# Subtractions read an operand from PSUM, and the repeated rows of the first tile are made in one stretch

## The chip, the cores and the metric

One Trainium2 chip, all 8 cores, each with an eighth of the batch; nothing is exchanged between them. The metric is the device time in microseconds of the slowest core.

## What is computed

```python
def _cin_layer(x0, hidden, W, b, n_fields, h_prev):
    Wr = W.reshape(W.shape[0], n_fields, h_prev)
    z = jnp.einsum('ofh,bef,beh->boe', Wr, x0, hidden) + b[:, None]
    return jax.nn.relu(z)
x0 = jnp.transpose(x, (0, 2, 1))                 # x: (512, 64, 32)
z1 = _cin_layer(x0, x0, W1, b1, F, F)            # W1: (128, 64*64)
direct1, nxt = (z1[:, :H1, :], z1[:, H1:, :])
hidden1 = jnp.transpose(nxt, (0, 2, 1))
z2 = _cin_layer(x0, hidden1, W2, b2, F, H1)      # W2: (64, 64*64)
out = jnp.concatenate([direct1, z2], axis=1)
return jnp.sum(out, axis=-1)                     # (512, 128)
```

Both layers are sums over all pairs of 64 fields. In layer 1 both factors are x, so a pair (f, h) and its mirror (h, f) share one product, and their two weights are added first; the squares x_f * x_f are a term of their own.

## The kernel before

A core has 2048 columns (batch times embedding), cut into four tiles of 512. Partitions carry pairs of fields. For a tile, `V` (kept in the two PSUM banks `Vp`) and `R` (eight blocks of 512 columns in SBUF, rows of x shifted by 4 partitions a block) give the products of layer 1: an instruction of VectorE multiplies one block of `R` with both banks of `Vp` (128 x 1024). There are eight such products in a tile. A "whole" one goes to TensorE in float32 (`z`, `w1_whole`, line 897: four matmul records of 512 columns). A "split" one is cut into a rounded high part, made by ScalarE (line 479, `x1_hi`), and the rest, `x - x_hi`, made by GpSimd (line 783, `x1_lo`), and goes to TensorE as four "high" matmuls (its two blocks of weights, each as high and as low part, line 906) and two "low" ones (line 915). Tile 0 has whole products only but two, tile 1 has four of each kind, tiles 2 and 3 split ones only. The squares go the split way too: ScalarE writes the square twice, as float32 to `squares` and rounded to `sq_hi` (line 462), and VectorE makes `sq_lo = squares - sq_hi` (`low_squares`, line 625); then two matmuls (lines 923, 924).

Layer 2 multiplies `R` with the hidden rows of layer 1. ScalarE takes the sum out of PSUM with bias and ReLU (`take_hidden`, line 500, to `hid`). For tile 0, `h_parts` holds the hidden rows as high part (line 509) and low part (`low_hidden`, VectorE, line 719, `hid - h_parts`), and four matmuls with a 0/1 matrix (`repeat_h`, line 865) repeat them over the partitions, into `acc2` and three banks `Hp`; for the other tiles a DMA repeats them (line 530) and ScalarE turns them into `Hp` (line 553). Six "turned" products per tile of 128 x 2048 (VectorE, line 708) and four "direct" ones of 128 x 1024 (GpSimd, line 805) feed TensorE (line 950, eight and four matmul records). At the end come `take_z2`, `join_z2`, `relu_z2` and `sum_rows` (lines 563, 738, 568, 744).

The start is special. The first tile's `R` and `V` are not loaded but made on the chip: x (64 rows) is split into a rounded part (ScalarE, line 431) and the rest (VectorE, line 640), and matmuls with a 0/1 matrix (`select`, loaded as float16 by line 571 and converted in line 635) repeat its rows: `repeat_r(n)` for blocks 1 to 7 (line 837), into one of three banks of `Hp` in turn, from which ScalarE copies it to `R` (`copy_r`, line 436), and `repeat_v` (line 845). Before them stand 11 matmuls on zeros (line 828). The weights of layer 1 come in nine parts (line 388); `w1 sum` adds the mirrored weights (line 610), `w1 high` rounds them (ScalarE, line 471) and `w1 low` subtracts (GpSimd, line 617).

The order of the work is written out by hand: `PE_ORDER`, `DVE_ORDER`, `ACT_ORDER` and `POOL_ORDER` list (what, tile, number), every engine does its list in that order, and semaphores join them. SP's queue issues the loads in a fixed order; `PACE` makes a load wait until a named product is made (`x_made`, `z_made`). Rings limit how far an engine runs ahead: three products `x1`, five `x1_hi` and `x1_lo`, three `z`, four `zp`. So VectorE may make the split product number s only when GpSimd has done the low part number s - 3.

Of the kernel before, what the change touches and what calls it, by code (L numbers as in the profile page):

```python
# [59 lines left out]
H_REPEATED = [0]  # L60
PACE = {
    ('w1', 6): ('whole', 0, 0),
    ('w1', 7): ('whole', 0, 1),
    ('w1', 8): ('whole', 0, 3),
    ('v', 1): ('whole', 0, 3),
    ('r', 1, 0): ('whole', 0, 2),
    ('r', 1, 1): ('split', 0, 6),
    ('r', 1, 2): ('split', 0, 5),
    ('r', 1, 3): ('whole', 0, 7),
    ('r', 1, 4): ('whole', 0, 4),  # L70
    ('w2', 1): ('whole', 0, 4),
    ('w2', 0): ('split', 1, 4),
    ('v', 2): ('split', 1, 5),
    ('r', 2, 0): ('split', 1, 5),
    ('r', 2, 1): ('whole', 1, 0),
    ('r', 2, 2): ('turned', 0, 5),
# [13 lines left out]
    ("repeat h", 0, 3), ("low", 1, 4), ("repeat h", 0, 1), ("squares", 1, 0), ("whole", 1, 7), ("whole", 1, 0),  # L90
    ("turned", 0, 5), ("direct", 0, 3), ("turned", 0, 2), ("turned", 0, 6), ("direct", 0, 0), ("direct", 0, 1),
    ("direct", 0, 2), ("high", 1, 5), ("high", 1, 6), ("low", 1, 5), ("low", 1, 6), ("turned", 0, 3), ("high", 2, 2),
    ("high", 2, 3), ("low", 2, 2), ("low", 2, 3), ("high", 2, 1), ("high", 2, 4), ("squares", 2, 0), ("high", 2, 7),
    ("low", 2, 1), ("low", 2, 4), ("low", 2, 7), ("turned", 0, 7), ("turned", 0, 4), ("direct", 1, 1),
# [926 lines left out]
```

## Time and profile before

| what | us |
|---|---|
| three runs | 128.35, 135.49, 127.84; median 128.35 |
| the profiled execution, its own time | 127.8 |
| its span, slowest core (core 2; the cores 124.4 to 125.5) | 125.5 |
| outside the span | 2.3 |
| busy on core 2: TensorE, VectorE, GpSimd, ScalarE | 116.9, 107.2, 102.4, 74.5 |

The span is from a core's first instruction to its last. A matmul record's end is modelled and lasts beyond the start of the next one, so TensorE's work is counted here by the distance from start to start of matmuls that stand close together. In a timeline, a row with "x3" is three instructions, and its duration is that of all three together.

### The profile page before, as it was taken

What the parts mean: (1) busy time and instruction counts of PE and PEld (TensorE: products, weight loads), DVE (VectorE), ACT (ScalarE), POOL (GpSimd) and SP (SyncE); (2) the same over time, 40 slices, a digit from 0 to 9 for tenths busy, and PEclk for the clock granted to TensorE, in tenths of its full rate; (3) what the DMA queues carried; (4) which work ended last, traced back from release to release, by engine and by line L of the source; (5) the groups of instructions that cost most, each with busy time, mean ns of one, the idle gap of its engine ahead of it and who ended that gap; (6) DMA issues with size and microseconds to landing.
All of it is one profiled execution on the core that took longest, in us unless ns stands there. A gap on an engine that the chain in (4) does not pass through costs nothing.

```text
span 125.0 us, 1412 instructions; the slowest of 8 cores (124.4 to 125.5 us)
## 1 busy us (share of the span) xinstructions
PE 117.5 (94%) x461; PEld 55.1 (44%) x461; DVE 107.0 (86%) x79; ACT 74.4 (60%) x114; POOL 102.2 (82%) x58
## 2 busy tenths in 40 slices
PE   6999999999799999999999999999999999999960
PEld 2465436646332245765333284585336633333310
DVE  0389995999999999999999999779999906999923
ACT  4278869792329527399999125999951229902022
POOL 0057999999999999499999999799999999991000
PEclk9999999999999999999999999999999999999996
DMA  4699999857156800349900000300000030000000
GB/s 78 202 277 201 219 215 294 287 168 182 75 168 83 338 4 0 84 57 236 367 19 0 0 0 0 84 0 0 5 0 0 0 84 0 0 0 0 0 8 3
DMA packets 6966, 11.68 MB, mean 93 GB/s; under 512 B 1264, under 2 KB 1776, under 8 KB 6960
## 3 DMA queue, kind: packets, MB, share of 16 engines
q1 hardware_dynamic: 6336, 10.72, 31.7%
q10 hardware_dynamic: 624, 0.88, 3.4%
q8 instruction: 3, 0.05, 0.2%
q14 instruction: 3, 0.02, 0.1%
HBM read 10.78 MB, written 0.03 MB: 87 GB/s over the span
## 4 chain that ended last, share of the span: by engine, by line
PE 43%; DVE 26%; ACT 12%; issue 10%; DMA 4%; POOL 1%; SPq 1%; DVEq 0%; ACTq 0%; POOLq 0%
PE acc L950 27%; DVE z L708 10%; PE acc L906 10%; DVE x L666 7%; ACT Hp L553 4%; PE acc L915 4%; DMA zp<-w_pairs 4%; DVE z L666 3%; DVE sq_lo L625 3%; ACT Vp L450 2%; DVE h_parts L719 2%; ACT R L436 2%; ACT w_hi L471 2%; PE acc L897 1%; ACT x_hi L479 1%
## 5 line engine op out<-in xcount | busy, mean ns | idle before, releaser
L708 DVE TENSOR_TENSOR z<-Hp,R 128x2048 f32<-128x2048 f32 x24 | 54.0, 2282 | 6.2 <-ACT Hp L553 6.1
L783 POOL TENSOR_TENSOR x_lo<-x,x_hi 128x1024 fp32r<-128x1024 f32 x22 | 53.5, 2469 | 2.5 <-ACT x_hi L479 2.5
L950 PE MATMUL acc<-z,w_sb 128*64 128x512 f32 x192 | 44.3, 596 | 0.3 <-DVE z L708 0.3
L805 POOL TENSOR_TENSOR zp<-Hd,R 128x1024 f32<-128x1024 f32 x16 | 38.0, 2411 | 0.0
L479 ACT ACTIVATE x_hi<-x 128x1024 fp32r<-128x1024 f32 x22 | 23.0, 1055 | 12.1 <-DVE x L666 10.5
L666 DVE TENSOR_TENSOR x<-Vp,R 128x1024 f32<-128x1024 f32 x22 | 26.1, 1213 | 1.6 <-ACT Vp L450 1.5
L950 PEld LDWEIGHTS acc<-z,w_sb 128*64 128x64 f32 x192 | 13.0, 136 | 27.6 <-issue 23.3
L906 PE MATMUL acc<-x_hi,w_hi 128*128 128x512 f32 x44 | 18.3, 415 | 0.5 <-ACT x_hi L479 0.3
L553 ACT ACTIVATE Hp<-Hd 32x512 f32<-32x512 f32 (+1 forms) x30 | 17.8, 594 | 1.5 <-DMA Hd<-hid 1.0
L897 PE MATMUL acc<-z,w_whole 128*128 128x512 f32 x38 | 17.6, 597 | 0.3 <-POOL w_whole L610 0.2
L906 PE MATMUL acc<-x_hi,w_lo 128*128 128x512 f32 x44 | 17.4, 396 | 0.0
L950 PE MATMUL acc<-zp,w_sb 128*64 128x512 f32 x64 | 15.4, 592 | 0.0
L617 POOL TENSOR_TENSOR w_lo<-w_whole,w_hi 128x256 fp32r<-128x256 f32 (+1 forms) x9 | 6.4, 720 | 8.0 <-ACT w_hi L471 7.9
L915 PE MATMUL acc<-x_lo,w_hi 128*128 128x512 f32 x44 | 12.1, 397 | 0.0
L906 PEld LDWEIGHTS acc<-x_hi,w_hi 128*128 128x128 f32 x44 | 8.3, 188 | 6.2 <-issue 3.6
L666 DVE TENSOR_TENSOR z<-Vp,R 128x1024 f32<-128x1024 f32 x9 | 10.8, 1214 | 0.0
L897 PEld LDWEIGHTS acc<-z,w_whole 128*128 128x128 f32 x38 | 7.0, 189 | 8.7 <-issue 6.9
L915 PEld LDWEIGHTS acc<-x_lo,w_hi 128*128 128x128 f32 x44 | 8.1, 188 | 2.8 <-POOL x_lo L783 1.0
L906 PEld LDWEIGHTS acc<-x_hi,w_lo 128*128 128x128 f32 x44 | 8.3, 188 | 1.9 <-issue 0.2
L950 PEld LDWEIGHTS acc<-zp,w_sb 128*64 128x64 f32 x64 | 4.6, 137 | 9.1 <-issue 8.5
L450 ACT ACTIVATE Vp<-V 32x512 f32<-32x512 f32 x12 | 7.1, 593 | 0.1
L568 ACT ACTIVATE rows<-joined,b_sb 64x512 f32<-64x512 f32 (+1 forms) x5 | 3.1, 629 | 5.5 <-DVE joined L738 5.4
(49 smaller groups left out, 73.4 us busy)
## 6 DMA issues: line engine op xcount, KB each, us to landing
R<-turned SPq DMA_DIRECT2D x3, 1024.0 KB, 8.2
R<-turned SPq DMA_DIRECT2D x5, 512.0 KB, 5.9
zp<-w_pairs SPq DMA_DIRECT2D x7, 256.0 KB, 5.1
w_sb<-w SPq DMA_DIRECT2D x2, 512.0 KB, 5.2
...
```

Of the source, the lines that this page charges most:

```text
L450: last = nc.scalar.activation(Vp[to:to + 32, 1, 0:w], v_of(t)[q:q + 32], ACT.Copy)
L479: nc.scalar.activation(x1_hi[:, s % PART_RING, :], x1[:, s % X_RING, :], ACT.Copy).then_inc(hi_made, 1)
L553: last = nc.scalar.activation(Hp[to:to + size, c - 1, 0:w], Hd[q:q + size, t % H_SLOTS, 0:w], ACT.Copy)
L617: builder.tensor_tensor(w1_lo[:, some, :], w1_whole[:, some, :], w1_hi[:, some, :].bitcast(f32), ALU.subtract).then_inc(w1_split[part], 1)
L666: return nc.vector.tensor_tensor(to.rearrange("p (n c w) -> p n c w", c=NC1, w=w), Vp[:, :, 0:w].unsqueeze(1).to_broadcast(shape), r_of(t) ...
L708: nc.vector.tensor_tensor(z[:, place % Z_RING, :].rearrange("p (n w) -> p n w", w=w), Hp[:, c - 1, 0:w].unsqueeze(1).to_broadcast([128, kg ...
L783: nc.gpsimd.tensor_tensor(x1_lo[:, s % PART_RING, :], x1[:, s % X_RING, :], x1_hi[:, s % PART_RING, :].bitcast(f32), ALU.subtract).then_in ...
L805: nc.gpsimd.tensor_tensor(zp[:, place % ZP_RING, :].rearrange("p (n w) -> p n w", w=w), Hd[:, t % H_SLOTS, 0:w].unsqueeze(1).to_broadcast( ...
L897: last = nc.tensor.matmul(acc[:, 0:w], w1_whole[:, k, :], z[:, place % Z_RING, n * w:(n + 1) * w], start=first and n == 0, stop=final and ...
L906: last = nc.tensor.matmul(acc[:, 0:w], w1_part[:, k, :], x1_hi[:, s % PART_RING, n * w:(n + 1) * w], start=first and n == 0 and w1_part is ...
L915: last = nc.tensor.matmul(acc[:, 0:w], w1_hi[:, k, :], x1_lo[:, s % PART_RING, n * w:(n + 1) * w], start=False, stop=final and k == ks[-1])
L950: last = nc.tensor.matmul(acc2[half * O2:(half + 1) * O2, t % 2, 0:w], w2_sb[:, j * kg + n, :], group[:, n * w:(n + 1) * w], start=first a ...
```

## The change

1. Operands in PSUM: the float32 square goes to a bank of `acc2` in place of the tile `squares` in SBUF, after the rounded one, and tile 0's hidden rows go to a bank of `Hp` in place of `hid`. `low_squares` and `low_hidden` read them there. New waits keep the banks apart (`repeat_h` waits for `sq_low_made[0]` and `[1]`, layer 2 of tiles 1 and 2 for `sq_low_made[t + 1]`, the square of tile 2 for tile 0's hidden rows, that of tile 3 for `joined_ready`, `take_hidden(0)` for `r_copied`).
2. The 0/1 matrix is loaded with 64 rows in place of 128; VectorE converts it for partitions 64 to 127, GpSimd for 0 to 63.
3. x is rounded in two halves of 256 columns, by ScalarE and by VectorE.
4. `repeat_r` goes through four banks (three of `Hp`, then `acc1`), and the seven of them stand together, ahead of the first product on TensorE; ScalarE's first `copy r` stands ahead of its first `w1 high`; the first `w1 sum` moves from VectorE to GpSimd.
5. All four orders and `PACE` are written anew. Tile 1 has five split products and three whole ones (before: four and four).

```diff
+R_BANKS = NC2
 PACE = {
-    ('r', 1, 3): ('whole', 0, 7),
+    ('r', 1, 3): ('whole', 0, 4),
...
+        def squares_of(t):
+            return acc2[:, 1 if t == 2 else 0, 0:WIDTHS[t]]
+        def hidden_of(t):
+            return Hp[64:128, 0, 0:WIDTHS[t]] if t == 0 else hid[64:128, 0:WIDTHS[t]]
+        def r_bank(place):
+            return Hp[:, place % R_BANKS, 0:WIDTHS[0]] if place % R_BANKS < NC2 - 1 else acc1[:, 0:WIDTHS[0]]
...
-                nc.scalar.activation(x_parts[0:F], x_first, ACT.Copy).then_inc(x_high, 1)
+                nc.scalar.activation(x_parts[0:F, 0:W // 2], x_first[:, 0:W // 2], ACT.Copy).then_inc(x_high, 1)
...
-                for to in (squares, sq_hi):
-                    nc.scalar.activation(to[:, 0:WIDTHS[t]], v, ACT.Square).then_inc(sq_made, 1)
+                nc.scalar.activation(sq_hi[:, 0:WIDTHS[t]], v, ACT.Square).then_inc(sq_made, 1)
...
+                nc.scalar.activation(squares_of(t), v, ACT.Square).then_inc(sq_made, 1)
...
-            builder.tensor_tensor(sq_lo[:, 0:w], squares[:, 0:w], sq_hi[:, 0:w].bitcast(f32),
+            builder.tensor_tensor(sq_lo[:, 0:w], squares_of(t), sq_hi[:, 0:w].bitcast(f32),
...
+            def split_x_high():
+                dve.wait_ge(x_loaded, 16)
+                nc.vector.tensor_copy(x_parts[0:F, W // 2:W], x_first[:, W // 2:W]).then_inc(x_high_second, 1)
...
-                nc.vector.tensor_tensor(h_parts[0:64, 0:w], hid[64:128, 0:w], h_parts[64:128, 0:w].bitcast(f32),
+                nc.vector.tensor_tensor(h_parts[0:64, 0:w], hidden_of(t), h_parts[64:128, 0:w].bitcast(f32),
...
+            def convert_selection():
+                pool.wait_ge(selection_loaded, 16)
+                nc.gpsimd.tensor_copy(select[0:F], select_half).then_inc(select_ready_second, 1)
+                pool.wait_ge(select_ready_second, 1)
...
-                if place >= NC2 - 1:
-                    pe.wait_ge(r_copied, place - (NC2 - 1) + 1)
+                if place >= R_BANKS:
+                    pe.wait_ge(r_copied, place - R_BANKS + 1)
...
-                    pe.wait_ge(sq_made, 2)
+                    pe.wait_ge(sq_low_made[0], 1)
+                    pe.wait_ge(sq_low_made[1], 1)
```

TensorE at the start of the program, from the last `repeat_v` (into `acc`) to the whole products of tile 0 (line 897; 946 in the changed kernel); before:

```order
L845 MATMUL acc<-x_hi,select_rounded 128x512
L837 MATMUL Hp<-x_hi,select_rounded 128x512
L889 MATMUL acc<-z,w_whole 128x512
L837 MATMUL Hp<-x_hi,select_rounded 128x512
L897 MATMUL acc<-z,w_whole 128x512
L837 MATMUL Hp<-x_hi,select_rounded 128x512
L897 MATMUL acc<-z,w_whole 128x512 x2
L837 MATMUL Hp<-x_hi,select_rounded 128x512
L897 MATMUL acc<-z,w_whole 128x512 x8
```

and now:

```order
L890 MATMUL acc<-x_hi,select_rounded 128x512
L881 MATMUL acc<-x_hi,select_rounded 128x512
L881 MATMUL Hp<-x_hi,select_rounded 128x512 x3
L938 MATMUL acc<-z,w_whole 128x512
L946 MATMUL acc<-z,w_whole 128x512 x11
L972 MATMUL acc<-sq_hi,w_sq_parts 128x512
```

The repeats that stood between the products (line 837) are four in a row now (line 881), the first of them into `acc` (the bank `acc1`).

VectorE from the last products of tile 0 to the low part of tile 0's hidden rows (`h_parts`); `z` is a whole product, `x` a split one, `sq_lo` the squares' low part, `w_sq_turn` and `w_sq_parts` the squares' weights; the first piece is before, the second now.

```order
L666 TENSOR_TENSOR x<-Vp,R 128x1024 x2
L666 TENSOR_TENSOR z<-Vp,R 128x1024
L725 TENSOR_SCALAR w_sq_turn<-w_sq,parity_sb 128x128
L729 SCALAR_TENSOR_TENSOR w_sq_parts<-w_sq_hi,parity_sb,w_sq_turn 128x128
L666 TENSOR_TENSOR z<-Vp,R 128x1024
L625 TENSOR_TENSOR sq_lo<-squares,sq_hi 128x512
L666 TENSOR_TENSOR x<-Vp,R 128x1024
L666 TENSOR_TENSOR z<-Vp,R 128x1024
L666 TENSOR_TENSOR x<-Vp,R 128x1024
L666 TENSOR_TENSOR z<-Vp,R 128x1024
L666 TENSOR_TENSOR x<-Vp,R 128x1024
L719 TENSOR_TENSOR h_parts<-hid,h_parts 64x512
```
```order
L637 TENSOR_TENSOR w_whole<-zp 128x256
L652 TENSOR_TENSOR sq_lo<-acc,sq_hi 128x512
L699 TENSOR_TENSOR x<-Vp,R 128x1024 x2
L699 TENSOR_TENSOR z<-Vp,R 128x1024 x3
L758 TENSOR_SCALAR w_sq_turn<-w_sq,parity_sb 128x128
L762 SCALAR_TENSOR_TENSOR w_sq_parts<-w_sq_hi,parity_sb,w_sq_turn 128x128
L699 TENSOR_TENSOR x<-Vp,R 128x1024 x2
L699 TENSOR_TENSOR z<-Vp,R 128x1024
L699 TENSOR_TENSOR x<-Vp,R 128x1024
L699 TENSOR_TENSOR z<-Vp,R 128x1024
L699 TENSOR_TENSOR x<-Vp,R 128x1024
L752 TENSOR_TENSOR h_parts<-Hp,h_parts 64x512
```

`sq_lo` of tile 0 stood last before tile 1's products and stands ahead of tile 0's split products now, with `acc` in place of `squares`; the squares' weights stand behind tile 0's last product; tile 1 has one more split product by then.

GpSimd from the weights' low parts (`w_lo`) over the low parts of the products (`x_lo`) to the direct products (`zp`) of tile 0; the first piece is before, the second now.

```order
L617 TENSOR_TENSOR w_lo<-w_whole,w_hi 128x256
L610 TENSOR_TENSOR w_whole<-zp 128x256 x2
L617 TENSOR_TENSOR w_lo<-w_whole,w_hi 128x256
L783 TENSOR_TENSOR x_lo<-x,x_hi 128x1024
L617 TENSOR_TENSOR w_lo<-w_whole,w_hi 128x256
L783 TENSOR_TENSOR x_lo<-x,x_hi 128x1024
L617 TENSOR_TENSOR w_lo<-w_whole,w_hi 128x256 x2
L783 TENSOR_TENSOR x_lo<-x,x_hi 128x1024 x3
L805 TENSOR_TENSOR zp<-Hd,R 128x1024 x4
```
```order
L644 TENSOR_TENSOR w_lo<-w_whole,w_hi 128x256
L637 TENSOR_TENSOR w_whole<-zp 128x256
L644 TENSOR_TENSOR w_lo<-w_whole,w_hi 128x256 x3
L818 TENSOR_TENSOR x_lo<-x,x_hi 128x1024 x6
L846 TENSOR_TENSOR zp<-Hd,R 128x1024 x4
```

The two low parts of tile 0 stood among the weights and stand behind all of them now, and six low parts in a row, not five in three pieces, lie ahead of the first direct product.

## Rows read from the trace of the kernel before

**Rows 1.** Windows of core 2; layer 1 of tile 0 ends at 24.04, tile 3's at 99.74.

```profile
core 2: us, PE busy (x) PEld busy (x) DVE busy (x) ACT busy (x) POOL busy (x), PEclk, DMA share, GB/s
24.04:70.47 46.43, 44.89 (x179) 20.96 (x179) 45.72 (x31) 30.96 (x44) 44.74 (x20) 1.00 0.44 127
70.47:99.74 29.27, 29.03 (x126) 16.34 (x128) 27.59 (x18) 16.88 (x22) 28.39 (x13) 1.00 0.04 10
```

**Rows 2.** The chain that ended last: start, us, what.

```profile
98.34 1.40 PE acc L915 x6
99.74 21.63 PE acc L950 x100
```

**Rows 3.** Groups by form: VectorE's subtractions, and a product that reads PSUM.

```profile
L625 DVE TENSOR_TENSOR sq_lo<-squares,sq_hi 128x512 fp32r<-128x512 f32 x4 | 6.2, 1558 | 0.0
L719 DVE TENSOR_TENSOR h_parts<-hid,h_parts 64x512 fp32r<-64x512 f32 x1 | 2.3, 2254 | 0.0
L674 DVE TENSOR_TENSOR z<-Vp,R 128x512 f32<-128x512 f32 x2 | 1.3, 686 | 0.0
L640 DVE TENSOR_TENSOR x_hi<-V,x_hi 64x512 fp32r<-64x512 f32 x1 | 0.7, 685 | 0.8 <-ACT x_hi L431 0.8
```

**Rows 4.** Lines 783, 805, 666: ns min/median/max; loads of `R`: us to landing.

```profile
L783 POOL TENSOR_TENSOR x_lo<-x,x_hi x22: 2362/2404/2869, 17.3 to 94.8; 128x1024 fp32r<-128x1024 f32 x22
L805 POOL TENSOR_TENSOR zp<-Hd,R x16: 2362/2384/2822, 32.1 to 111.1; 128x1024 f32<-128x1024 f32 x16
L666 DVE TENSOR_TENSOR x<-Vp,R x22: 1208/1215/1225, 12.6 to 92.4; 128x1024 f32<-128x1024 f32 x22
DMA to landing us min/median/max: 3.5/6.2/11.4
```

**Rows 5.** Timeline of the start: start, us, engine, what [idle before <-releaser].

```profile
4.58 0.40 PEld L828 LDWEIGHTS acc<-warm 128*128 128x128 bf16 x2 [0.28 <-issue]
5.23 0.19 PEld L837 LDWEIGHTS Hp<-x_hi,select_rounded 128*128 128x128 f32 x1 [0.25 <-issue]
6.46 0.29 DVE L610 TENSOR_TENSOR w_whole<-zp 128x128 f32<-128x128 f32 x1 [1.34 <-DMA zp<-w_pairs]
7.00 1.55 ACT L436 ACTIVATE R<-Hp 128x512 f32<-128x512 f32 x3
12.55 2.36 DVE L666 TENSOR_TENSOR x<-Vp,R 128x1024 f32<-128x1024 f32 x2 [0.65 <-ACT R L436]
15.96 0.82 DVE L725 TENSOR_SCALAR w_sq_turn<-w_sq,parity_sb 128x128 f32<-128x128 f32 x1
17.45 1.21 DVE L666 TENSOR_TENSOR z<-Vp,R 128x1024 f32<-128x1024 f32 x1
21.84 1.23 DVE L666 TENSOR_TENSOR x<-Vp,R 128x1024 f32<-128x1024 f32 x1 [1.54 <-ACT Vp L450]
```

**Rows 6.** Timeline of GpSimd: its first sum of weights, and two runs of low parts.

```profile
8.91 0.46 POOL L610 TENSOR_TENSOR w_whole<-zp 128x128 f32<-128x128 f32 x1 [1.21 <-DMA zp<-w_pairs]
...
19.71 1.18 POOL L617 TENSOR_TENSOR w_lo<-w_whole,w_hi 128x256 fp32r<-128x256 f32 x1
...
23.21 1.43 POOL L617 TENSOR_TENSOR w_lo<-w_whole,w_hi 128x256 fp32r<-128x256 f32 x2
```

**Rows 7.** Timeline 30 to 70: runs of equal instructions, and the third `sq_lo`.

```profile
33.32 3.60 PE L897 MATMUL acc<-z,w_whole 128*128 128x512 f32 x8
...
37.08 4.47 DVE L708 TENSOR_TENSOR z<-Hp,R 128x2048 f32<-128x2048 f32 x2
...
41.47 2.34 DVE L666 TENSOR_TENSOR x<-Vp,R 128x1024 f32<-128x1024 f32 x2
...
41.85 9.43 POOL L783 TENSOR_TENSOR x_lo<-x,x_hi 128x1024 fp32r<-128x1024 f32 x4
...
54.85 1.08 DVE L625 TENSOR_TENSOR sq_lo<-squares,sq_hi 128x512 fp32r<-128x512 f32 x1
```

**Rows 8.** Timeline of the tail: VectorE's products of tile 3.

```profile
104.76 8.89 DVE L708 TENSOR_TENSOR z<-Hp,R 128x2048 f32<-128x2048 f32 x4 [3.97 <-ACT Hp L553]
```

More of the change, by code:

```diff
@@ L90 @@
[L90 to L94, printed above, removed]
@@ L100 @@
[L100 to L103 removed]
+    ("repeat v", 0, 2), ("repeat r", 0, 4), ("repeat r", 0, 5), ("repeat r", 0, 6), ("repeat r", 0, 7),
+    ("first half", 0, 0), ("whole", 0, 0), ("whole", 0, 2), ("whole", 0, 1), ("whole", 0, 3), ("whole", 0, 7),
@@ L104 @@
+    ("turned", 3, 3), ("turned", 3, 6),
 ]
 DVE_ORDER = [
-    ("selection", 0, 0), ("split x", 0, 0), ("w1 sum", 0, 0), ("first half", 0, 0), ("whole", 0, 0), ("whole", 0, 1),
-    ("whole", 0, 3), ("w1 sum", 0, 3), ("whole", 0, 2), ("split", 0, 6), ("split", 0, 5), ("whole", 0, 7),
-    ("squares weights", 0, 0), ("whole", 0, 4), ("squares low", 0, 0), ("split", 1, 3), ("whole", 1, 2),
-    ("split", 1, 4), ("whole", 1, 1), ("split", 1, 5), ("hidden low", 0, 0), ("whole", 1, 7), ("squares low", 1, 0),
@@ L118 @@
[L118 to L121 removed]
+    ("selection", 0, 0), ("split x high", 0, 0), ("split x", 0, 0), ("first half", 0, 0), ("whole", 0, 0),
@@ new lines @@
+    ("whole", 0, 2), ("whole", 0, 1), ("w1 sum", 0, 3), ("squares low", 0, 0), ("split", 0, 5), ("split", 0, 6),
+    ("whole", 0, 3), ("whole", 0, 7), ("whole", 0, 4), ("squares weights", 0, 0), ("split", 1, 0), ("split", 1, 5),
+    ("whole", 1, 2), ("split", 1, 4), ("whole", 1, 7), ("split", 1, 6), ("hidden low", 0, 0), ("squares low", 1, 0),
+    ("split", 1, 1), ("whole", 1, 3), ("turned", 0, 2), ("turned", 0, 3), ("split", 2, 3), ("split", 2, 2),
+    ("squares low", 2, 0), ("turned", 0, 5), ("turned", 0, 6), ("turned", 0, 4), ("split", 2, 4), ("turned", 0, 7),
@@ L140 @@
-    ("relu z2", 3, 1),
+    ("split x", 0, 0), ("copy r", 0, 1), ("w1 high", 0, 0), ("copy r", 0, 2), ("copy r", 0, 3), ("square", 0, 0),
+    ("w1 high", 0, 1), ("w1 high", 0, 2), ("copy r", 0, 4), ("copy r", 0, 5), ("copy r", 0, 6), ("w1 high", 0, 3),
+    ("w1 high", 0, 4), ("copy r", 0, 7), ("w1 high", 0, 5), ("high", 0, 5), ("w1 high", 0, 6), ("high", 0, 6),
+    ("w1 high", 0, 7), ("squares weights high", 0, 0), ("w1 high", 0, 8), ("copy v", 1, 0), ("square", 1, 0),
+    ("high", 1, 0), ("high", 1, 5), ("take direct", 0, 0), ("take hidden", 0, 0), ("high", 1, 4),
@@ L760, in _ @@
                     split_x()
+                if what == "split x high":
+                    split_x_high()
                 if what == "hidden low":
```

137 lines of the change are left out of this document (76 added, 61 removed).

## The prediction

> **What bounds the kernel now.** I read the windows first, to see how each engine stands in each stage, then the chain of waits from its end, then the groups by form for what the change touches, and last the timeline of the start.
>
> The chain ends in 100 matmuls of layer 2 without a gap, 21.63 us from 99.74 on, then 4.1 us of joining, summing and storing to the end of the span [rows 2]. These 100 matmuls and what follows stand in the changed kernel too (nine turned and seven direct groups), so the end is set by one moment, T3, at which TensorE has finished layer 1 of tile 3: 99.74. The end can come earlier only as far as T3 does.
>
> TensorE's work up to there, counted from start to start: 0.233 us for a matmul record of the split kind (1.40 for 6), 0.216 for layer 2 (21.63 for 100) [rows 2], 0.43 for a whole one (8 records in 3.60, the last one's own 0.6 left out: 3.0 over 7) [rows 7]. From T0, the end of layer 1 of tile 0 at 24.04, to T3 there are 80 high, 40 low, 6 square and 4 repeating records (130 x 0.233 = 30.3), 16 whole ones (6.9) and 156 of layer 2 (33.7): 70.9 us of work in 75.7 us [rows 1], so 4.8 us idle, nearly all before 70 (from 70.47 on the windows have it busy 29.03 of 29.27). VectorE is busy 45.72 of 46.43 us from 24.04 to 70.47, GpSimd 44.74 [rows 1]. So TensorE carries the end, and what makes it wait in the first part is VectorE, with GpSimd close behind: three engines stand near their limit, and a gain on one is worth only what the other two let pass.
>
> **Part 1, operands in PSUM.** VectorE subtracts two SBUF tiles four times for the squares, mean 1558 ns, and once for the hidden rows, 2254 ns for 512 columns. The same size with one factor in PSUM takes 686 ns, and two SBUF tiles at 4.4 us, when GpSimd does nothing, 685 [rows 3]. The third `sq_lo` took 1.08 us and the others more [rows 7, 3]. So the surplus is a quarrel with GpSimd, and GpSimd shows its side: its `x_lo` goes up from 2404 to 2869 ns, its `zp` from 2384 to 2822 [rows 4], and a `w_lo` beside a subtraction took 1.18 where two take 1.43 [rows 6]. I take 0.69 for each of the five: VectorE saves 4 x 1.56 + 2.25 - 5 x 0.69 = 5.0 us. Bounds: 0.69 from the product in PSUM, 1.08 from the cheapest subtraction seen, which would leave 3.1. GpSimd saves 0.45 in each of four: 1.8 us. For ScalarE, writing the square to PSUM is taken to cost what it does to SBUF. The new waits are cheap by position: `repeat_h` for the squares' low part of tile 1 (it is VectorE's next instruction after the hidden rows' low part: 0.7 us later, with TensorE's whole products to cover it), those of layer 2 for subtractions done 20 us before.
>
> The Trainium skill, "VectorE: DVE Perf Modes", section on the SBUF-src errata, gives a PSUM source 120 cycles of fixed cost and an SBUF source 58: a rule against this part. By it the five would cost 0.065 us more each, 0.3 in all, on top of 0.69. The rows have 686 beside 685, no difference, and I leave it out.
>
> **Parts 2 and 3, the matrix and x.** x's low part would be ready some 0.2 us earlier. But the first repeat's weights went in at 5.23, just behind the last of the 11 matmuls on zeros (weights at 4.58 to 4.98, then that matmul) [rows 5]; these cover the gain. GpSimd's new conversion is not in the trace: it lies between 0 and the 0.73 us of a `w_lo` with 256 columns, and has 1 us of cover. I take 0 for both.
>
> **Part 4, the start.** VectorE waited 1.34 us for the first weights and then added them, 6.46 to 6.75, before the first product [rows 5]. In the changed kernel GpSimd adds them and VectorE starts about 6.1. But its third product needs the second copy of R. In the trace ScalarE makes three from 7.00 to 8.55 [rows 5]; in the changed order the second one stands behind the first `w1 high`, which waits for GpSimd's sum (6.4 + 0.46 [rows 6] + 0.3 for the rounding): it starts at 7.3 and ends at 7.9, about where VectorE's third product starts in the trace too. So that lead is lost again. What stays: `sq_lo` of tile 0 fills the wait for copy 5 (0.65 us stood there [rows 5]), and the squares' weights (15.96 to 17.45 [rows 5]) leave the path to tile 0's last product, which comes at 17.7 and not 18.7. With it comes V of tile 1, three us of ScalarE, and tile 1's first product: 20.9 for 21.84 [rows 5]. VectorE is 0.9 us ahead, and `sq_lo` of tile 0 is already done.
>
> TensorE gains nothing here. It has the three late repeats ahead of the first product, but the whole products then wait for weights' sums as before. Against it stands GpSimd: all nine `w_lo` stand ahead of its first `x_lo`. From 8.9 on [rows 6] it has two instructions of 128 columns (0.46) and thirteen of 256 (0.71, from 1.43 for two), 10.1 us, and some 0.4 of waiting for ScalarE's rounding, to 19.4; two `x_lo` of 2.34 (start to start: 9.43 for 4 [rows 7]) end at 24.1, and two matmuls later T0 is at 24.7, for 24.04 before: **0.6 us lost**.
>
> **Part 5, the rest up to T3.** Work of TensorE: a whole product less (4 x 0.43), a split one more (6 x 0.233): 70.6 for 70.9, **0.3 gained**. VectorE, start to start 1.13 for a product of 1024, 2.2 for a turned one (2.34 and 4.47 for two [rows 7]), from 20.9: at the end of tile 0's last turned product and the first six splits of tile 2 it stands at 52.6 with `sq_lo` of tile 2; in the trace it stands there, with that `sq_lo`, at 55.9 [rows 7]. That is 3.3 us earlier: 0.9 from the start, 1.6 + 0.9 + 0.4 from the subtractions, less 0.5 to 0.8 for one wait. That wait is new: the load of R blocks 4 and 5 of tile 1 is paced by tile 0's last product, so issued at 17.7; before it goes out as product 7 is made, at 16.0 (the squares' weights follow that product at 15.96 [rows 5]). VectorE wants it at 22.05. Landing takes 3.5 to 11.4 us, the median 6.2 [rows 4], so 21.2 to 29.1; I take 22.7, since the queue is emptier by then than in the median case.
>
> GpSimd: from 19.4 on 23 `x_lo` (one more) and 16 `zp`; 32 of them stand ahead of T3: 32 x 2.34 = 74.9, end 94.3, two matmuls more 94.8. TensorE: 24.7 + 70.6 = 95.3 without any wait. So VectorE no longer sets T3; the other two do, 0.5 us apart. Without a wait TensorE would win the whole 4.8 us. I do not believe in none: with ends this close each hand-over costs some 0.05 to 0.1 us, ScalarE has `square` of tile 3 ahead of tile 2's hidden rows (1.2 us, which holds VectorE's next turned product), and one high part of tile 2 stands behind two turns. I leave 1.8 us idle. **4.8 - 1.8 = 3.0 gained.**
>
> T3 = 24.7 + 70.6 + 1.8 = 97.1, 2.6 us earlier. The tail holds: hidden rows to VectorE's first product took 5.0 us (99.74 to 104.76 [rows 8]), then six of 2.2, so VectorE ends 18.3 us after T3 and TensorE needs it 1.7 us before the end of its 21.6.
>
> **Sum**, against the profiled execution's own 127.8 us (span 125.5 and 2.3 around it): +0.6 - 0.3 - 3.0 = -2.7, rounded with the walk's 2.6 to 125.2 us. The median of the runs shown is 128.35, 0.4% above the profiled one; the forecast is 2.0% below the one and 2.5% below the other.
>
> **Rivals.**
> A: the waits really go. For it: TensorE needs hardly any product within 0.3 us of its making in my walk. T3 95.5, time 127.8 - 4.2 = 123.6.
> B: the orders hold TensorE. VectorE's stalls on the ring of three (it cannot pass GpSimd, whose `x_lo` is one more) and on ScalarE's order give back 1.5 us more: T3 98.6, time 126.7. For it: GpSimd's and TensorE's sums meet within 0.5 us.
> C, slower: the paced load of R blocks 4 and 5. One mechanism: VectorE stands at 22.05 until it lands. It decides against the change once it costs more than 3.8 us, landing after 25.9, 8.2 us from its issue; at the longest landing seen, 11.4 [rows 4], the wait is 7.0, and the time 127.8 + 7.0 - 3.8 = 131.0, over 2% slower. Against it: the longest landings belong to a busy queue.
> D: the change does not do what it says: an operand in PSUM does not spare GpSimd's quarrel, the five stay at 8.5 us. Then VectorE keeps only its 0.9 us, and GpSimd has one `x_lo` more: about 127.6. Against it: the products that read `Vp` take 1208 to 1225 ns beside a busy GpSimd, with no exception in 22 [rows 4].
>
> **How the numbers follow.** The forecast 0.42, A 0.18, B 0.25, C 0.07, D 0.08. Predicted 125.2. The range takes A's end and B's whole, and stops short of C: 123.4 to 127.7. About 2% is what a measurement of this kernel can tell from no change. Faster by more: A and four fifths of the forecast, 0.52. Within: the rest of the forecast, B, D, 0.41. Slower: C, 0.07.
>
> **What would show it.** In the changed profile: `sq_lo` and `h_parts` at 0.69 us and no `x_lo` over 2.45; VectorE's first product of tile 1 at 20.9 and the next without much wait; GpSimd's first `x_lo` at 19.4; T0 at 24.7; T3 at 97.1 and then again 100 matmuls without a gap. The forecast is wrong if T0 is past 25.5, if the wait for R exceeds 2 us, or if TensorE is idle over 3 us between T0 and T3.

## The result, and the profile after

| | us |
|---|---|
| changed kernel, 4 runs | median 136.58 (136.23 to 136.76) |
| kernel before, 4 runs beside it | median 129.03 (127.84 to 135.49) |
| ratio | 1.062, 95% interval 1.049 to 1.075 |
| profiled execution of the changed kernel | 136.76; span 135.0 on core 4, the cores 128.9 to 135.0 |

Slower by 6%, where the forecast was 2.5% faster (125.2 us) with a range of 123.4 to 127.7. The forecast is wrong in sign. In some executions, of any kernel, the cores of one die or of both show a lower granted clock and the time is longer; no ratio here rests on such executions.

The chain of waits of core 4 still ends in 100 matmuls, which take what they took in [rows 2], and it shows a long entry of a kind that the chain of before has only at the start of the program: a transfer (a shorter one, of R, stands at 32.37 with 3.30 us).

```profile
51.59 0.55 ACTq L557
...
52.17 9.41 DMA Hd<-hid
...
66.37 2.07 PE acc L955 x4
...
109.24 21.63 PE acc L1002 x100
```

T3 is at 109.24, for 99.74. The timeline of core 4 around that transfer:

```profile
47.97 1.22 DVE L699 TENSOR_TENSOR x<-Vp,R 128x1024 f32<-128x1024 f32 x1
49.10 2.28 DVE L741 TENSOR_TENSOR z<-Hp,R 128x2048 f32<-128x2048 f32 x1
...
49.22 1.06 ACT L503 ACTIVATE x_hi<-x 128x1024 fp32r<-128x1024 f32 x1 [7.26 <-DVE x L699]
...
50.19 0.66 ACT L564 ACTIVATE rows<-acc,b_sb 64x512 f32<-64x512 f32 x1
...
50.88 0.68 ACT L527 ACTIVATE hid<-acc,b_sb 64x512 f32<-64x512 f32 x1
...
51.41 0.92 SPq L392 DMA_DIRECT2D R<-turned  x2
51.59 1.20 ACTq L557 DMA_DIRECT2D Hd<-hid  x2
...
61.60 3.63 ACT L580 ACTIVATE Hp<-Hd 64x512 f32<-64x512 f32 x6 [6.70 <-DMA Hd<-hid]
...
62.84 2.29 DVE L741 TENSOR_TENSOR z<-Hp,R 128x2048 f32<-128x2048 f32 x1 [8.06 <-ACT Hp L580]
...
66.37 0.79 PE L955 MATMUL acc<-x_hi,w_hi 128*128 128x512 f32 x1 [6.94 <-ACT x_hi L503]
```

And the same place in the timeline of the kernel before, core 2:

```profile
47.06 2.27 DVE L708 TENSOR_TENSOR z<-Hp,R 128x2048 f32<-128x2048 f32 x1
47.17 1.06 ACT L479 ACTIVATE x_hi<-x 128x1024 fp32r<-128x1024 f32 x1 [2.27 <-DVE x L666]
...
50.39 2.27 DVE L708 TENSOR_TENSOR z<-Hp,R 128x2048 f32<-128x2048 f32 x1
50.57 1.16 ACTq L530 DMA_DIRECT2D Hd<-hid  x2
52.70 0.92 SPq L379 DMA_DIRECT2D R<-turned  x2
54.92 1.21 ACT L553 ACTIVATE Hp<-Hd 64x512 f32<-64x512 f32 x2
```

Two transfers start here. One is small and urgent: tile 1's hidden rows, 2 x 128 KB, from which ScalarE turns, VectorE multiplies and TensorE lives. The other is large and not urgent: R for tile 3, 2 x 1 MB. No entry in `PACE` holds it; it starts when tile 0's slot of `R` is free, in both traces with VectorE's last turned product of tile 0. Before, the hidden rows' issue had a lead of 2.1 us on every core. In the changed kernel R is 0.01 to 0.18 us ahead on every core, although the cores stand up to 2 us apart: over the cores' medians R's issue went from 52.0 to 50.4 and the hidden rows' from 49.9 to 50.4.

That they meet so exactly has its reason in the orders. Both now count from one split product of VectorE, at 47.97. Behind it VectorE makes one turned product (2.3 us), which frees R; ScalarE, which needs the same split product for its next rounding, rounds it, takes the direct rows and takes the hidden rows (1.06, 0.66 and 0.68 us, 2.4 together), and issues their load. In the order of before VectorE had a turned product, a split one and a turned one behind the corresponding split product, 5.6 us, and ScalarE the same three instructions and a wait for TensorE.

From issue to the first turn the hidden rows take 6.9 to 10.0 us on the eight cores. The tile's own view gives the landings on core 4; the smallest is that of an undisturbed load.

```profile
DMA to landing us min/median/max: 2.2/2.4/9.4
```

What TensorE loses is read from windows of core 4 (the columns are those of [rows 1]):

```profile
51.60:66.40 14.80, 7.86 (x35) 5.36 (x31) 6.74 (x6) 6.68 (x10) 8.46 (x5) 0.86 0.55 160
66.40:80.00 13.60, 13.60 (x50) 5.28 (x52) 10.24 (x8) 9.19 (x14) 13.60 (x6) 0.78 0.00 1
```

In the first TensorE stands 6.94 us; in the second it never stands, but its granted clock is 0.78 of full speed, a mean over a stretch at 1.2 GHz, after the idle gap, and one at 2.4.

The steps of part 1, by contrast, came out as forecast. Groups by form of core 4, and the lines 818 and 846 (answering to [rows 3, 4]):

```profile
L652 DVE TENSOR_TENSOR sq_lo<-acc,sq_hi 128x512 fp32r<-128x512 f32 x4 | 2.7, 686 | 1.0 <-ACT acc L486 1.0
L752 DVE TENSOR_TENSOR h_parts<-Hp,h_parts 64x512 fp32r<-64x512 f32 x1 | 0.7, 693 | 0.0
```

```profile
L818 POOL TENSOR_TENSOR x_lo<-x,x_hi x23: 2355/2389/2420, 18.8 to 105.5; 128x1024 fp32r<-128x1024 f32 x23
L846 POOL TENSOR_TENSOR zp<-Hd,R x16: 2345/2374/2407, 34.2 to 121.9; 128x1024 f32<-128x1024 f32 x16
```

The start, from timelines of core 4 (answering to [rows 5]):

```profile
4.42 0.35 DVE L662 CAST select_rounded<-low_half 64x380 fp32r<-64x380 f16 x1 [3.29 <-DMA low_half<-selection]
...
18.80 4.78 POOL L818 TENSOR_TENSOR x_lo<-x,x_hi 128x1024 fp32r<-128x1024 f32 x2
...
20.80 1.23 DVE L699 TENSOR_TENSOR x<-Vp,R 128x1024 f32<-128x1024 f32 x1 [1.80 <-ACT Vp L463]
...
23.09 1.27 PE L964 MATMUL acc<-x_lo,w_hi 128*128 128x512 f32 x4
24.01 1.23 DVE L699 TENSOR_TENSOR x<-Vp,R 128x1024 f32<-128x1024 f32 x1 [1.99 <-DMA R<-turned]
```

T0 is 23.09 + 4 x 0.233 = 24.02 (forecast 24.7). The wait for R blocks 4 and 5 is there and too long: 0.92 to 2.29 us on the eight cores.

### The profile page after: what moved, and what is told of

Read it like the earlier page. It is cut to its first block, busy times and chain, and to the rows that moved or that the text cites. A ratio compares the mean times of both kernels' runs of the same rounds, so it can differ in the third digit from the quotient of the medians.

```text
span 135.0 us, 1429 instructions; the slowest of 8 cores (128.9 to 135.0 us)
## 1 busy us (share of the span) xinstructions
PE 119.1 (88%) x463; PEld 56.0 (41%) x463; DVE 102.7 (76%) x79; ACT 74.9 (56%) x115; POOL 103.5 (77%) x61
## 4 chain that ended last, share of the span: by engine, by line
PE 26%; DVE 20%; issue 13%; DMA 9%; ACT 7%; ACTq 1%; DVEq 0%
PE acc L1002 20%; DVE z L741 13%; DMA Hd<-hid 7%; DVE x L699 5%; PE acc L955 4%; DMA R<-turned 2%; ACT Hp L580 2%; PE acc L964 2%; ACT x_hi L503 2%; ACTq L557 1%; DVE sums L777 1%; ACT hid L527 1%; DVE sq_lo L652 1%; ACT rows L564 1%; DVE joined L771 0%
## 5 line engine op out<-in xcount | busy, mean ns | idle before, releaser
L741 DVE TENSOR_TENSOR z<-Hp,R 128x2048 f32<-128x2048 f32 x24 | 53.9, 2283 | 17.0 <-ACT Hp L580 13.6
L818 POOL TENSOR_TENSOR x_lo<-x,x_hi 128x1024 fp32r<-128x1024 f32 x23 | 54.5, 2389 | 10.0 <-ACT x_hi L503 9.8
L1002 PE MATMUL acc<-z,w_sb 128*64 128x512 f32 x192 | 45.5, 614 | 0.2 <-DVE z L741 0.2
L503 ACT ACTIVATE x_hi<-x 128x1024 fp32r<-128x1024 f32 x23 | 24.0, 1055 | 21.1 <-DVE x L699 20.9
L699 DVE TENSOR_TENSOR x<-Vp,R 128x1024 f32<-128x1024 f32 x23 | 27.5, 1216 | 4.5 <-DMA R<-turned 2.0
L955 PE MATMUL acc<-x_hi,w_hi 128*128 128x512 f32 x46 | 19.2, 417 | 8.0 <-ACT x_hi L503 8.0
L955 PE MATMUL acc<-x_hi,w_lo 128*128 128x512 f32 x46 | 18.7, 406 | 0.0
L946 PE MATMUL acc<-z,w_whole 128*128 128x512 f32 x34 | 15.7, 601 | 1.0 <-DVE w_whole L637 0.6
L964 PE MATMUL acc<-x_lo,w_hi 128*128 128x512 f32 x46 | 14.0, 412 | 0.0
L946 PEld LDWEIGHTS acc<-z,w_whole 128*128 128x128 f32 x34 | 6.2, 190 | 9.7 <-issue 6.9
L699 DVE TENSOR_TENSOR z<-Vp,R 128x1024 f32<-128x1024 f32 x8 | 9.5, 1212 | 0.0
```

Of the source, the lines that this page charges most:

```text
L503: nc.scalar.activation(x1_hi[:, s % PART_RING, :], x1[:, s % X_RING, :], ACT.Copy).then_inc(hi_made, 1)
L699: return nc.vector.tensor_tensor(to.rearrange("p (n c w) -> p n c w", c=NC1, w=w), Vp[:, :, 0:w].unsqueeze(1).to_broadcast(shape), r_of(t) ...
L741: nc.vector.tensor_tensor(z[:, place % Z_RING, :].rearrange("p (n w) -> p n w", w=w), Hp[:, c - 1, 0:w].unsqueeze(1).to_broadcast([128, kg ...
L818: nc.gpsimd.tensor_tensor(x1_lo[:, s % PART_RING, :], x1[:, s % X_RING, :], x1_hi[:, s % PART_RING, :].bitcast(f32), ALU.subtract).then_in ...
L946: last = nc.tensor.matmul(acc[:, 0:w], w1_whole[:, k, :], z[:, place % Z_RING, n * w:(n + 1) * w], start=first and n == 0, stop=final and ...
L955: last = nc.tensor.matmul(acc[:, 0:w], w1_part[:, k, :], x1_hi[:, s % PART_RING, n * w:(n + 1) * w], start=first and n == 0 and w1_part is ...
```

## The experiments

"Theory Q" is the theory formed from these rows: the hidden rows' load stands in the queues behind R for tile 3. Two of its words are to be tested apart, that it is this load, and what of it matters, its place or its bytes. "Fixed" below is the changed kernel with one line more in `PACE`, as in the first experiment. Each ratio is to the kernel before in runs on the same chip; experiments 5, 6, 12 and 13 ran on one chip, the fixed kernel itself on two others.

The expectations count the runs otherwise than this text: their "fourth experiment" and e4_r3_r1_paced are experiment 9 here, their "thirteenth run" is experiment 10, their "sixth run" and e6 experiment 6, e8_hidden_first is experiment 12, and the first experiment and e1_r3_paced are the same.

**1 and 2: the order of the two loads, from both sides.** First the changed kernel with R for tile 3 held until a product of tile 1:

```diff
 PACE = {
+    ('r', 3, 0): ('turned', 1, 5),
```

> The changed kernel, with one entry more in PACE: the first load of R for tile 3 waits until the product turned (1, 5) is made, which itself needs tile 1's hidden rows. Theory Q (the load of the hidden rows stands in the DMA engines behind 2 MB of R for tile 3): the rows land some 3 us after their issue, TensorE's clock stays at 1.0, and the time falls from 136.6 by 9 to 12 us, to 124.5 to 127.5. Rival O (the new orders themselves stall VectorE and TensorE, and the late load only fills a wait that is there anyway): under 4 us, 133 or more. Rival K (what costs is the halved clock after the gap, from another cause): the clock stays at 0.97 and the time falls by less than 5 us.

Measured: 126.84 us, ratio 0.994 (0.989 to 0.999). Timeline of core 4, and its windows at the places of those above:

```profile
50.42 1.13 ACTq L558 DMA_DIRECT2D Hd<-hid  x2
...
53.76 3.64 ACT L581 ACTIVATE Hp<-Hd 64x512 f32<-64x512 f32 x6
...
57.32 0.92 SPq L393 DMA_DIRECT2D R<-turned  x2
```

```profile
51.60:66.40 14.80, 14.80 (x68) 8.46 (x66) 12.97 (x9) 14.45 (x21) 14.46 (x7) 1.00 0.54 119
66.40:80.00 13.60, 13.60 (x63) 5.83 (x59) 12.60 (x10) 5.73 (x9) 12.28 (x6) 1.00 0.20 61
```

That is theory Q's time. The hidden rows land 2.2 to 2.4 us after their issue on every core, and the turns start 3.3 us after it, with no wait for a transfer. Core 4's T3 is 98.65, 10.6 us earlier than in the changed kernel. Of these, 6.9 are the gap; 63 matmul records for 50 in the second window, 13 x 0.216, are 2.8 us that the lower clock cost; 0.9 lie elsewhere.

Then the kernel before, with the hidden rows made late on purpose and nothing else changed:

```diff
                 act.wait_ge(hid_ready, t + 1)
+                if t == 1:
+                    act.wait_ge(z_made, last_turned(0) + 1)
```

> The kernel before, with one wait more on ScalarE: tile 1's hidden rows are sent only when tile 0's last turned product is made, which is also what frees the loads of R for tile 3. So the order of the two loads is that of the changed kernel, in the old orders. Theory Q: the rows land 8 to 11 us after their issue in place of about 3, and the time rises by 6 to 11 us, to 134 to 139. Rival O: only ScalarE's wait of 2 us shows, at most 2.5 us more, 128 to 130.5.

Measured: 133.07 us in the one run of six that can be compared, so there is no ratio; the kernel before took 127.16 to 128.06. The spans of its cores, and those of cores 0, 1 and 4 to 7 of the profiled run, are 127.7 to 131.7, for 124.0 to 126.3. Core 7's timeline:

```profile
51.88 0.92 SPq L379 DMA_DIRECT2D R<-turned  x2
51.94 1.12 ACTq L532 DMA_DIRECT2D Hd<-hid  x2
...
61.58 4.86 ACT L555 ACTIVATE Hp<-Hd 64x512 f32<-64x512 f32 x8 [6.40 <-DMA Hd<-hid]
```

The time lies 0.9 us below Q's range and 2.6 above O's. So the stall can be taken out of the changed kernel with one line, and the kernel before can be given it with two, without any other part of the change. Q holds for which load it is; what the stall costs in the old orders rests on one run.

**3: how far ahead is enough, and how many bytes (two runs).** The changed kernel with ScalarE's take of the hidden rows ahead of that of the direct rows, which puts the hidden rows' issue 0.4 to 0.56 us ahead of R's:

```diff
-("take direct", 1, 0), ("take hidden", 1, 0)
+("take hidden", 1, 0), ("take direct", 1, 0)
```

> The changed kernel with two instructions of ScalarE swapped: it takes tile 1's hidden rows ahead of its direct rows (0.67 us), so the load of the hidden rows is issued 0.7 us earlier. R for tile 3 stays unpaced. Theory Q (order of issue decides, since who is queued first lands first): the hidden rows' load is now issued about 0.5 us ahead of R for tile 3 instead of 0.01 to 0.2 us behind it; where both halves of it (it is two instructions, some 1.1 us together) stand ahead the turns wait for nothing, and where its second half falls behind R's first a part of the wait stays. Time 126 to 130, far below 136.6. Rival (R's 2 MB slow every other load near them, by bandwidth, whoever was first): the hidden rows still take 6 us and more from issue to turn, time 134 to 136.

Measured: 135.21 us, ratio 1.054 (1.049 to 1.059). The rival's number, not Q's. Core 2:

```profile
50.26 1.14 ACTq L557 DMA_DIRECT2D Hd<-hid  x2
50.81 0.97 SPq L392 DMA_DIRECT2D R<-turned  x2
...
59.96 3.63 ACT L580 ACTIVATE Hp<-Hd 64x512 f32<-64x512 f32 x6 [5.82 <-DMA Hd<-hid]
```

From issue to first turn the eight cores took 6.3 to 9.7 us, with the issue ahead. But each load is two instructions, and the two of the hidden rows fared differently. Core 2's two loads of the hidden rows, then the two of R (ns of the issuing instructions, their first and last start, and the landings):

```profile
L557 ACTq DMA_DIRECT2D Hd<-hid x2: 490/552/614, 50.3 to 50.8; - x2
DMA to landing us min/median/max: 2.2/5.7/9.2
```

```profile
L392 SPq DMA_DIRECT2D R<-turned x2: 368/460/553, 50.8 to 51.2; - x2
DMA to landing us min/median/max: 9.3/10.4/11.5
```

The first load of the hidden rows, issued 0.55 us ahead of R's first, landed in 2.2 us, as if alone; the second, issued 0.03 ahead of R's first, took 9.2 and landed together with it. It is so on every core: with a lead of 0.46 to 0.56 us 2.2 to 2.3 us on seven cores, with 0.39 3.9 us on core 1, and for the second instruction, from 0.04 us ahead to 0.13 behind, 5.8 to 9.2. So the rival has the time, but its mechanism, that R slows every load near it whoever was first, isn't what the trace shows; a part of Q's own expectation (the second half falls behind, and a part of the wait stays) came true, with all of the wait in place of a part.

And only half of R ahead of the hidden rows:

```diff
 PACE = {
+    ('r', 3, 1): ('turned', 1, 5),
```

> The changed kernel with one entry more in PACE: the second half of R for tile 3 (1 MB) waits for tile 1's last turned product, the first half (1 MB) stays where it is, 0.01 to 0.2 us ahead of the load of tile 1's hidden rows. A dose between the changed kernel (2 MB ahead, hidden rows 6.9 to 10.0 us from issue to first turn) and the one with both halves held (3.3 us). Theory Q (the hidden rows' small load stands behind the bytes of R that were queued before it): half the bytes, so the first turn about 5.0 to 6.5 us after the issue, a wait of 1.5 to 3.5 us in place of 3.6 to 6.7, spans of 125 to 129.5 us, time about 129.5. Rival (it is not the bytes but that the two issues fall together, or a load of R of any size): waits as in the changed kernel, time about 135.

Measured: 134.54 us, ratio 1.054 (1.049 to 1.058); 6.6 to 8.5 us from issue to turn (the changed kernel: 6.9 to 10.0), spans 127.7 to 133.1. Over the cores' medians issue to turn fell from 8.5 to 7.5 us, where 3.3 is the undisturbed value; the expectation of a proportional dose missed. The transfer view of core 4 between 48 and 64, in 40 slices of 0.4 us (busy tenths of the transfer engines, and GB/s):

```profile
DMA  0000000000007997989999964000000000000000
GB/s 0 0 0 0 0 20 0 0 0 0 0 0 97 159 133 133 174 271 399 410 405 399 328 200 159 10 0 0 0 0 0 0 0 0 0 0 0 0 0 0
```

The engines are seven to nine tenths busy from 52.8 on, but carry 97 to 174 GB/s for 2 us and reach 400 only after 55.2; the 1.3 MB are through at 58.4, and the hidden rows with them. What takes the first 2 us isn't shown by any row here.

Nor was this run the dose that it was meant to be. In the changed kernel, too, only R's first 1 MB is out when the hidden rows' first load is issued; its second follows 0.4 us later. And the hidden rows land with that first 1 MB. Their second load landed 0.6 to 0.7 us behind it on seven cores of the changed kernel (1.9 on core 4), 0.2 to 0.5 behind it here, and within 0.5 of it in the run before. So what was taken away here is what stood behind the hidden rows' first load, and whether less than 1 MB ahead would cost less wasn't tried.

Taken together, by the lead of the hidden rows' issue over R's:

| run | lead, us | issue to first turn, us |
|---|---|---|
| before, with operands in PSUM alone (experiment 4) | 0.86 to 0.92 | 3.3 |
| changed, hidden rows taken first | 0.39 to 0.56 | 6.3 to 9.7 |
| changed | -0.01 to -0.18 | 6.9 to 10.0 |
| before, hidden rows held | -0.06 | 6.9 to 9.6 (cores 4 to 7) |
| changed, half of R ahead | -0.01 to -0.18 | 6.6 to 8.5 |
| fixed (R some 7 us later) | 7 | 3.3 |

The lead is that of the first of the two instructions; the second is issued some 0.53 us later. In experiment 4 it is still 0.33 to 0.39 us ahead of R's first, and lands in 2.4 to 2.6 us. So what counts is that both are issued ahead of R's first load: 0.33 us was enough on eight cores, 0.39 was not quite on one, and 0.04 was not on any.

**4 and 5: part 1, in the old orders and in the new.** Part 1 alone in the kernel before (diff as in the change), then the fixed kernel with part 1 undone (`squares` and `hid` in SBUF again).

> The kernel before with part 1 of the change alone: the float32 squares and tile 0's hidden rows in PSUM, all four orders and all loads as they were. VectorE's five subtractions take 0.69 us each and save it 5.0 us. Theory Q with part 1 good in itself: 125 to 127.5 if the freed time moves the last turned product of tile 0 no further than the hidden rows' issue. But VectorE reaches that product up to 2.5 us earlier (it ended at 52.66, the rows' issue was at 50.57), so the loads of R may come ahead of the hidden rows here too: then 130 to 136, and the hidden rows take over 6 us to land. Rival O: no less than 127.5, with the rows landing in 3 us.

> e1_r3_paced (126.8 us) with part 1 undone: the float32 squares and tile 0's hidden rows in SBUF again, orders and waits unchanged. If the operands in PSUM are worth VectorE's time: the five subtractions take 1.1 to 2.3 us again, VectorE does 5 us more work and GpSimd 1.8 us more, and the time rises by 1.5 to 4 us, to 128.3 to 131. Rival (the place of the operand costs nothing at the end, since the slack is elsewhere): 126.3 to 127.5.

Measured: alone 128.5 us, ratio 1.004 (0.997 to 1.011), which is rival O's number; the collision that was feared didn't come, with R 0.86 us or more behind. Undone in the fixed kernel 134.15, ratio 1.045 (1.040 to 1.050), more than the 128.3 to 131 expected, so it is worth 5% there. In the old orders it isn't worth nothing: on the median core the span falls from 124.8 to 123.2, T3 from 99.1 to 97.5. But the slowest core stays at 125.9, in the profiled run core 5, whose first sum of weights had to wait for its load until 9.35 us (for 6.46 in [rows 5]), and another core in other runs, of which there is no trace. The gain is real on seven cores and the metric is the eighth. In the new orders its price is paid in one place; timeline of core 2 with part 1 undone:

```profile
30.21 1.89 DVE L754 TENSOR_TENSOR h_parts<-hid,h_parts 64x512 fp32r<-64x512 f32 x1
...
32.13 2.72 DVE L654 TENSOR_TENSOR sq_lo<-squares,sq_hi 128x512 fp32r<-128x512 f32 x1
34.77 1.21 DVE L701 TENSOR_TENSOR x<-Vp,R 128x1024 f32<-128x1024 f32 x1
...
34.99 0.76 PE L913 MATMUL acc<-h_parts,select_rounded 128*128 128x512 f32 x1 [3.56 <-DVE sq_lo L654]
```

`repeat_h` waits for `sq_low_made[1]`. With operands in PSUM the two subtractions take 1.4 us and that wait is 0.3; with operands in SBUF they take 4.6, TensorE stands 3.6 us (2.3 to 4.4 by core), and the granted clock of the window from 24 to 40 is 0.82. The new orders are laid out around short subtractions.

**6 to 8: parts 2 and 3.** The fixed kernel with the matrix of 128 rows, converted by VectorE alone; then with x in one piece too; and the first experiment's kernel once more.

```diff
-                nc.vector.tensor_copy(select[F:2 * F], select_half)
+                nc.vector.tensor_copy(select, select_half)
```

> e1_r3_paced with part 2 undone: the 0/1 matrix is loaded with 128 rows and converted by VectorE alone. In the changed kernel its landing came at 3.7 to 4.4 us on the eight cores, in the kernel before at 3.0 to 3.5. If the 64 rows are what makes it late: landing at 3.0 to 3.5 again, TensorE's first repeat 0.4 to 0.9 us earlier, and the time 0 to 0.8 us lower (126.0 to 126.8), as GpSimd's and the loads' paces hide a part. Rival (the late landing is chance or comes from other loads): landing stays at 3.7 or more and nothing changes.

> The first experiment's kernel (the changed kernel, R for tile 3 held back) with parts 2 and 3 undone: the matrix with 128 rows, converted by VectorE alone, and x rounded in one piece by ScalarE. If both parts are worth nothing, as forecast (their gain is covered by the 11 matmuls on zeros): 0.99 to 1.0 of the time before, 126.8 to 127.4. If the matrix with 64 rows is worth what the sixth run hinted at: 1.0 or above, 128 us and more.

> The kernel of the first experiment again (the changed kernel with the load of R for tile 3 held until tile 1's last turned product), in more rounds and beside the other kernels of this call, since it is the base of several comparisons. Expected as then: 126.8 us, 0.99 of the time before, interval within 0.985 to 1.0.

Measured: 0.999 (0.994 to 1.004); 0.992 (0.989 to 0.996); 0.993 (0.989 to 0.996). With both parts undone the time is that of the fixed kernel: together they are worth nothing, as forecast. With part 2 alone undone the matrix was there earlier, as expected, but the time wasn't lower; its 0.6% above the other two isn't explained, and it ran on another chip than they did. The timelines of core 4 show the matrix's conversion, with both parts undone and then in the repeated run of the fixed kernel:

```profile
3.45 0.36 DVE L663 CAST select_rounded<-low_half 128x380 fp32r<-128x380 f16 x1 [2.31 <-DMA low_half<-selection]
```

```profile
4.19 0.35 DVE L663 CAST select_rounded<-low_half 64x380 fp32r<-64x380 f16 x1 [3.05 <-DMA low_half<-selection]
```

**9 to 13: where the fixed kernel's last 1.9 us went.** It takes 126.8 to 127.1 us; the forecast was 125.2. Tried were the load of R blocks 4 and 5 (paced one product earlier, then two), and ScalarE's order.

```diff
-    ('r', 1, 3): ('whole', 0, 4),
+    ('r', 1, 3): ('whole', 0, 7),
```

> As e1_r3_paced, and the load of R blocks 4 and 5 of tile 1 paced by product 7 of tile 0 again, not by product 4, so 1.1 us earlier. VectorE's wait for it, 1.99 us in the changed kernel, falls to about 0.9. Theory Q with my sum of terms: 0.3 to 1.1 us below e1_r3_paced, since VectorE sets the pace of TensorE up to about 50 us. Rival (GpSimd sets it): the same as e1_r3_paced within 0.3 us.

Measured: 126.74 us, 0.992 (0.986 to 0.999); the wait 0.35 to 1.41 us by core, for 0.65 to 1.80 in the first experiment, the time the same. On top of it, tile 1's hidden rows ahead of its direct rows (as in experiment 3), and then `('r', 1, 3): ('whole', 0, 3)`:

> The fourth experiment's kernel (R for tile 3 held until tile 1's last turned product, R blocks 4 and 5 of tile 1 until its last whole product of tile 0, 126.7 us) with ScalarE taking tile 1's hidden rows ahead of its direct rows. In the chain of the slowest core the 0.67 us of the direct rows stand ahead of the hidden rows, and the chain goes on over their load and the turns to VectorE's product. If that chain sets the time, 0.5 to 0.7 us less, 126.1. Rival (TensorE then waits elsewhere, as it did after the hidden rows of tile 2 were moved ahead): no change, 126.5 to 127.

> The thirteenth run's kernel (R for tile 3 held back, tile 1's hidden rows taken ahead of its direct rows) with the load of R blocks 4 and 5 of tile 1 paced by tile 0's first whole product after the split ones in place of the next, so issued some 1.1 us earlier, right behind blocks 2 and 3. Theory (that load's wait sets the slowest core): VectorE's wait for it falls by up to 1 us on every core, the slowest core's most; spans of 122.8 to 124.5, time 126.0 to 126.4. Rival (TensorE and GpSimd set the pace, the wait is filled up later): the wait falls but the time stays at 126.7, or the load only lands as late as before since the queue is full.

Measured: 126.72, 0.991 (0.988 to 0.995), and 126.72, 0.989 (0.985 to 0.993). Neither differs from the first experiment beyond its interval. The rivals had it right each time. In the last the wait is 0.59 to 1.72 us: issued earlier than in experiment 9, the load isn't waited for less. What the wait does set is which core is slowest when it is long. In the repeated run core 7 had the longest one, and the longest span, 126.3 with the other cores at 123.4 to 125.2:

```profile
25.25 1.22 DVE L700 TENSOR_TENSOR x<-Vp,R 128x1024 f32<-128x1024 f32 x1 [3.68 <-DMA R<-turned]
```

Last, in the kernel of experiment 9, the hidden and direct rows of tile 2 ahead of the square of tile 3, which the chain of the fixed kernel seemed to ask for; and the same with parts 2 and 3 undone.

```diff
-("square", 3, 0), ("take hidden", 2, 0), ("take direct", 2, 0)
+("take hidden", 2, 0), ("take direct", 2, 0), ("square", 3, 0)
```

> e4_r3_r1_paced (126.7 us) with ScalarE's order changed at one place: tile 2's hidden and direct rows are taken ahead of tile 3's square, not behind it. In e1_r3_paced TensorE ended layer 1 of tile 2 at 77.2 and the hidden rows were taken at 77.88, and VectorE then stood 2.67 us for the turned rows. If this chain sets T3: the wait falls by about 1.1 us and the time by 0.5 to 1.1 us, to 125.6 to 126.2. Rival (the square itself is as urgent, since VectorE waits for it too, 1.00 us): no gain, 126.4 to 127.2.

> e8_hidden_first with parts 2 and 3 undone: 128 rows of the 0/1 matrix, x rounded by ScalarE in one piece. If the gains of e6 and e8 add: 125.0 to 126.0, the lowest of all, 1.5 to 2.5% below the kernel before. Rival (the start is hidden behind the weights' loads): the same as e8_hidden_first within 0.3 us.

Measured: 129.4 us, 1.008 (1.004 to 1.012), and 129.64, 1.013 (1.008 to 1.018), slower than without (0.992, on another chip) and above the ranges of theory and rival. TensorE gets a wait that it didn't have, 1.39 us on all eight cores, between 92 and 96; core 4:

```profile
96.06 1.51 PE L1003 MATMUL acc<-z,w_sb 128*64 128x512 f32 x6 [1.39 <-DVE z L742]
```

## Why the prediction was wrong

**Part 5, the walk up to T3: the step that failed.** It brought VectorE's place forward and asked what VectorE and TensorE would do with it. It didn't ask what the earlier product releases. Tile 0's last turned product frees R's slot, and behind it on SP's queue stands an unpaced load of 2 MB; in the trace of before it was issued 2.1 us behind the hidden rows. The forecast put VectorE 3.3 us earlier and TensorE's end of tile 0 0.6 later, which alone is more than 2.1, and the new orders of VectorE and ScalarE, laid beside each other from the split product at 47.97 on, which both wait for, give 2.3 us against 2.4. It followed the one load whose `PACE` entry the diff touched, and not the one that no entry holds. Shown by experiments 1 and 2; the cost is 10.6 us of T3 on core 4, and 136.6 us in place of 126.8.

**Part 1, 5.0 us of VectorE and 1.8 of GpSimd: right in its durations.** 0.69 us each for 0.69, no `x_lo` over 2.42 (bound 2.45). Called cheap by position, the new wait of `repeat_h` is cheap only because of this. The rule of the Trainium skill, "VectorE: DVE Perf Modes", section on the SBUF-src errata, on a dearer PSUM source isn't seen: 686 ns with the operand in PSUM, as with two in SBUF beside an idle GpSimd (685, [rows 3]).

**Parts 2 and 3, nothing: right in sum, wrong in reason.** The forecast had x's low part 0.2 us earlier and hidden. In the traces the matrix of 64 rows is converted from 3.71 to 4.42 us on, by core, for 2.98 to 3.50 before, and the first repeat's weights go in at 5.47 to 6.18, for 5.08 to 5.43. It costs nothing in the end by the run with both parts undone; where it is absorbed wasn't followed.

**Part 4, the start.** VectorE's first product of tile 1 at 20.80, forecast 20.9. GpSimd's first `x_lo` at 18.80 for 19.4: its run of fifteen weights' instructions began at 8.09 and not 8.9, and took 10.7 us for 10.5. T0 at 24.02 for 24.7: the 0.6 us of loss didn't happen.

**Part 5, the wait for R: mis-sized.** 2.0 us on core 4 for 0.5 to 0.8, and above 2 us, which was named as a sign of error, on two cores (2.04 and 2.29). With it VectorE stood at 54.7 after its first six splits of tile 2, not at 52.6 (51.30, three products of 1.13 to its next place): 1.35 from this wait, 0.64 before its product at 38.5. It was ahead of the trace of before by 1.2 us and not by 3.3, and that was still enough for the collision.

**The idle time, 4.8 to 1.8: mis-sized too.** With the stall taken out, T3 on core 4 is 98.65 and T0 23.96, so 74.7 - 70.6 = 4.1 us idle; the core with the earliest T3 (97.59) has 3.2, and the slowest, core 7 (T0 24.34, T3 99.50), 4.6. On that core, which sets the metric, hardly anything of the 3.0 us was gained. The median core's T3 is 98.6, T3 of rival B, and the time 126.8 to 127.1 is B's 126.7. B's mechanism isn't shown: two changes of ScalarE's order gained nothing or lost 1%. One reading behind the term was wrong as well: the forecast put nearly all of the 4.8 us before 70, from the busy time of the windows, in which a matmul's modelled end covers small gaps. Counted from start to start (some records are missing, so the sums fall short), the kernel before has 1.7 us idle up to 40, 1.6 from 40 to 70 and 1.4 behind 70 on core 2, the fixed kernel 1.9, 0.4 and 1.2 on core 4. So what was gained was gained between 40 and 70, and nearly nothing before and behind it. No single cause of what is left was found.

**The other rivals.** A (123.6) didn't come, nor C: its load of blocks 4 and 5 costs at most 3.7 us, not 7. But C's mechanism, VectorE waiting for a transfer behind a busy queue, is the one that decided, at a load that I hadn't looked at. D is refuted by the durations.
